# Causal attention stage: one software pipeline over four batches at a time, in sixteen slots, in place of two phases per batch

### What is the reference?

```python
x = x + tanh(g_xattn[0]) * causal_attention(layernorm(x), ctx, ctx, ...)
x = x + tanh(g_ffn[0])   * ternary_ffn(layernorm(x), ...)
x = x + tanh(g_xattn[1]) * relative_position_attention(layernorm(x), ctx, ctx, ...)
x = x + tanh(g_ffn[1])   * mixture_of_experts(layernorm(x), ...)
```

```python
query, key, value = q @ w_q + b_q, k @ w_k + b_k, v @ w_v + b_v      # 16 heads of 16 features
scores = where(causal_mask, -inf, einsum('bhqd,bhkd->bhqk', query, key))
attn = softmax(scores, axis=-1)
data = einsum('bhqk,bhkd->bhqd', attn, value)
return data.transpose(1, 0, 2, 3).reshape(B, S, -1) @ w_o + b_o
```

### What does the change do?

The diff touches `causal_attention` only; the other three stages stay as they are.

- `run` becomes a Python loop over i = -4 to 16, fully unrolled. An iteration works on up to five batches: the maxima of batch i+1 (`max_of`), exponentials and weighting of i (`exp_of`), the reads of the packed parts of i+2 (`read`), the nine projections of i+3 (`fill`), the loading, moments and normalising of i+4 (`norm`), and the tail of i-1 (`tail`).
- An iteration has sixteen slots. Maxima chunk c is in slot c, exponential chunk c in slot c+3 (`LAG`), the fills in slots 0, 1, 2, 3, 5, 6, 8, 9, 12, the moments in slot 9, normalising in 13, the maxima's transposes and the shift in 12, the tail's four PE steps in slots 2, 4, 7 and 10, the weighings in slots 6, 9, 12 and 15.
- PSUM: maxima and exponentials get two banks each (`ps_max`, `ps_exp`); in return `ps_av` and `ps_t` have one bank each instead of two.
- Exponential chunks are ordered by groups of four heads: two chunks of the first key tile, one of the second (`exp_chunk`), so that a group can be weighed after every third chunk.
- `q6` and `k6` become rings of three, `v1` a ring of four; the memsets at the start grow with them.
- SP's order in an iteration: residual loads, all twelve reads (after a wait for the packed parts and for the scores that used the ring's tile last), ctx and x, all six packed parts, output writes, shift rows.
- POOL's order: bias to the residual, four low parts, inverse root.

Its core:

```diff
-        ps_s = [pb(f"ps_s{i}", [P, 512], F32) for i in range(2)]
-        ps_av = [pb(f"ps_av{i}", [P, 512], F32) for i in range(2)]
-        ps_t = [pb(f"ps_t{i}", [P, 512], F32) for i in range(2)]
+        ps_max = [pb(f"ps_max{i}", [P, 512], F32) for i in range(2)]
+        ps_exp = [pb(f"ps_exp{i}", [P, 512], F32) for i in range(2)]
+        ps_av, ps_t = pb("ps_av", [P, 512], F32), pb("ps_t", [P, 512], F32)
...
+        RING, VALUES = 3, 4
+        SLOTS = 16
+        LAG = 3
+        FILL_SLOTS = (0, 1, 2, 3, 5, 6, 8, 9, 12)
+        MOMENTS, NORMAL, SHIFT = 9, 13, 12
+        TURN_0, TURN_1, TURN_Z, PRODUCT_Y = 2, 4, 7, 10
...
+            def step(i, max_of, exp_of, read, fill, norm, tail):          # SP
+                if tail is not None:
+                    sp.wait_ge(out_written, START + 128 * tail)
+                    for k, t, strip in strips:
+                        sp.dma_start(strip, x_mix[tail, k, t]).then_inc(res_loaded, 16)
+                if read is not None:
+                    sp.wait_ge(packed_out, START + 96 * read + 96)
+                    if read >= RING:
+                        sp.wait_ge(rescored, START + (read - RING + 1) * CH)
...
+                if norm is not None:
+                    if fill is not None:
+                        sp.wait_ge(projected, START + FILLS * fill + QK)
+                    sp.dma_start(ctx_in[:], c_rows[norm]).then_inc(ctx_loaded, 16)
+                    sp.dma_start(x_in[:], x_rows[norm]).then_inc(x_loaded, 16)
+                if fill is not None:
+                    pack_parts(fill, 0)
+                    pack_parts(fill, 1)
+                if tail is not None:
+                    sp.wait_ge(out_ready, START + tail + 1)
...
+            def step(i, max_of, exp_of, read, fill, norm, tail):          # PE
+                for s in range(SLOTS):
+                    if max_of is not None and s < CH:
+                        find_max(max_of, s)
+                    if max_of is not None and s == SHIFT:
+                        pe.wait_ge(maxed, START + max_of * CH + CH)
+                        if tail is not None:
+                            pe.wait_ge(out_ready, START + tail + 1)
...
+                    if fill is not None and fill_at(s) is not None:
+                        project(fill, fill_at(s))
+                    if exp_of is not None and 0 <= s - LAG < CH:
+                        score(exp_of, s - LAG)
+                    if exp_of is not None and s >= 6 and s % 3 == 0:
+                        weigh(exp_of, s // 3 - 2)
...
```

More of the change, by code:

```diff
@@ L149, in causal_attention, with run, fill_at, max_chunk @@
         rows_of = lambda part: part.rearrange("(e d h) t -> d e (h t)", e=ND, d=DH)
[L151 to L161, removed]
+        def run(step):
+            for i in range(-4, B + 1):
+                step(i, max_of=i + 1 if 0 <= i + 1 < B else None, exp_of=i if 0 <= i < B else None,
+                     read=i + 2 if 0 <= i + 2 < B else None, fill=i + 3 if 0 <= i + 3 < B else None,
+                     norm=i + 4 if 0 <= i + 4 < B else None, tail=i - 1 if i >= 1 else None)
+        def fill_at(s):
+            return FILL_SLOTS.index(s) if s in FILL_SLOTS else None
+        def max_chunk(c):
+            return (0, 4, 4 * c) if c < 4 else (1, 2, 2 * (c - 4))
+        def exp_chunk(c):
+            g, k = divmod(c, 3)
+            return (0, 2, 4 * g + 2 * k) if k < 2 else (1, 4, 4 * g)
         @block.sync
@@ L198, in step @@
[L198 to L214, removed]
+                        sp.dma_start(q6[max_of % RING][PR + n:PR + n + 1, :, :], part[:]).then_inc(shift_set, 16)
+            run(step)
             sp.wait_ge(out_written, START + 128 * B)
@@ L301, in project @@
                     dve.wait_ge(projected, START + b * FILLS + f + 1)
-                    dve.tensor_tensor(v1[par][:, :, :, 0:DH],
+                    if b >= VALUES:
+                        dve.wait_ge(weighed, START + 2 * (b - VALUES) + 2)
+                    dve.tensor_tensor(v1[b % VALUES][:, :, :, 0:DH],
                                       bank[:].rearrange("p (t h d) -> p t h d", t=NT, h=H),
                                       bcast(bv[:], NT).rearrange("p t (h d) -> p t h d", h=H), ALU.add).then_inc(v_ready, 1)
[L306 to L313, removed]
-                                          AX.X, ALU.max).then_inc(maxed, 1)
[L315 to L336, removed]
-                        tile = ps_t[1 - t][:].rearrange("p (h c) -> p h c", c=32)
@@ L408, in _, with project @@
+            run(step)
         @block.tensor
         def _(pe):
-            def project(b, par, f):
-                out = ps_proj[(par + f) % 2]
+            def project(b, f):
+                out = ps_proj[(b + f) % 2]
                 if f < QK:
@@ L538, in _ @@
             pe.wait_ge(folded, START + 7)
-            run(pe, step)
+            run(step)
     nc.clear_and_free_semaphores(sems)
```

316 lines of the change are left out of this document (167 added, 149 removed).

### What does the profiler show before the change?

How to read it: one execution, slowest core, us unless ns; L and a number is a source line. 1 busy time by engine, 2 the same in 40 slices (tenths; PEclk the granted TensorE clock), 3 DMA queues, 4 the chain that set the end, 5 groups by cost and what they waited for, 6 DMA issues and landing times. The chain is left out here.

```text
span 2623.7 us, 54622 instructions
## 1 busy us (share of the span) xinstructions
PE 1866.5 (71%) x22307; PEld 1389.7 (53%) x22308; DVE 1286.0 (49%) x2422; ACT 823.7 (31%) x1484; POOL 561.4 (21%) x519
## 2 busy tenths in 40 slices
PE   4777777776477456898888889788657647667764
PEld 3545554543376334676766667566435525445543
DVE  4444544442677315676666666666447741111113
ACT  2333333322222132433444444234225531111110
POOL 1111111110000110100110210001010027888880
PEclk8888889888688775887887888787866659899895
DMA  4454445442211343223223321411012126556566
GB/s 91 89 99 85 82 94 104 81 85 50 83 58 62 123 90 76 62 51 66 68 64 70 78 66 38 78 28 33 23 57 79 64 72 136 115 129 127 129 115 198
DMA packets 234029, 216.37 MB, mean 82 GB/s; under 512 B 62724, under 2 KB 212718, under 8 KB 233312
## 3 DMA queue, kind: packets, MB, share of 16 engines
q1 hardware_dynamic: 200224, 179.01, 29.0%
q0 software_dynamic: 24576, 27.05, 6.2%
q10 hardware_dynamic: 9024, 7.35, 0.9%
HBM read 147.08 MB, written 72.45 MB: 84 GB/s over the span
## 5 line engine op out<-in xcount | busy, mean ns | idle before, releaser
L1233 DVE TENSOR_TENSOR r_score<-r_ps_s,r_score 128x512 f32<-128x512 f32 x256 | 172.8, 689 | 66.1 <-PE r_ps_s L1483 62.3
L2039 DVE TENSOR_TENSOR e_hT<-e_sil,e_ps_gu 128x256 f32<-128x256 f32 x64 | 26.9, 421 | 324.3 <-ACT e_sil L2061 196.9
L1212 DVE TENSOR_TENSOR r_score<-r_score,r_ps_t 128x1024 f32<-128x1024 f32 x128 | 154.6, 1218 | 47.8 <-PE r_ps_t L1463 45.8
L1323 ACT ACTIVATE r_score<-r_ps_s 128x512 f32<-128x512 f32 x256 | 145.7, 612 | 100.0 <-PE r_ps_s L1452 98.8
L1452 PE MATMUL r_ps_s<-r_q,r_rk 96*128 96x64 bf16 x2048 | 148.7, 236 | 26.8 <-ACT r_score L1323 13.4
L1452 PEld LDWEIGHTS r_ps_s<-r_q,r_rk 96*128 96x128 bf16 x2048 | 128.2, 119 | 55.2 <-ACT r_score L1323 24.7
L2068 ACT ACTIVATE e_y<-e_ps_y,e_rows 128x256 f32<-128x256 f32 x128 | 53.6, 470 | 327.2 <-DMA base_scratch<-e_y,k_token 163.4
L2000 POOL DMA_INDIRECT e_rows<-rows_w_scratch,k_token x128 | 134.9, 1054 | 96.6 <-DVE e_h_last L2027 57.7
L313 DVE TENSOR_REDUCE a_row_max<-a_ps_s 128x2 f32<-128x512 f32 (+1 forms) x192 | 127.4, 685 | 56.9 <-PE a_ps_s L478 51.6
L1483 PE MATMUL r_ps_s<-r_q,r_k 96*128 96x64 bf16 x2048 | 115.7, 203 | 45.7 <-DMA r_k<-parts_scratch 30.9
L1310 ACT ACTIVATE r_score<-r_score 128x1024 f32<-128x1024 f32 x128 | 136.7, 1080 | 24.6 <-DVE r_score L1212 24.0
(11 more groups left out here) (297 smaller groups left out, 4248.8 us busy)
## 6 DMA issues: line engine op xcount, KB each, us to landing
a_q<-parts_scratch SPq DMA_DIRECT2D x96, 128.0 KB, 4.1
a_k<-parts_scratch SPq DMA_DIRECT2D x96, 128.0 KB, 4.2
r_q<-parts_scratch SPq DMA_DIRECT2D x96, 128.0 KB, 3.1
e_wg<-in_L_ffn_expert_wg SPq DMA_DIRECT2D x64, 128.0 KB
e_wu<-in_L_ffn_expert_wu SPq DMA_DIRECT2D x64, 128.0 KB
e_wd<-in_L_ffn_expert_wd SPq DMA_DIRECT2D x64, 128.0 KB
r_k<-parts_scratch SPq DMA_DIRECT2D x4, 1536.0 KB, 14.3
rows_w_scratch<-m_row SPq DMA_DIRECT2D x8, 640.0 KB, 3.2
```

The source lines that it names most:

```text
L1212: dve.tensor_tensor(part, part, bcast(ps_t[m % 2][:], NT), ALU.add).then_inc(shifted, 1)
L1233: dve.tensor_tensor(part, ps_s[c % 2][:].rearrange("p (c e q) -> p c q e", c=4, e=2), part, ALU.add).then_inc(added, 1)
L1323: act.activation(by_query[1 - par][:, c // 8, :, q0:q0 + 8, :], ps_s[c % 2][:].rearrange("p (q c e) -> p c q e", c=HC, e=2), ACT.Copy).the ...
```

### How fast was the old version?

| | us |
|---|---|
| median of 3 timed runs | 2617.09 |
| lowest and highest | 2615.79, 2618.28 |
| profiled execution: its span, first to last instruction | 2623.7 |

### Did it help?

The edit saved 5.5% of the run time.

| | us |
|---|---|
| changed kernel, median of 4 runs | 2472.32 (2466.02 to 2476.7) |
| kernel before, median of 4 runs | 2617.12 (2615.79 to 2618.28) |
| ratio, 95% interval | 0.9448 [0.9429, 0.9466] |
| forecast | 2430, range 2404 to 2485 |
| profiled execution of the changed kernel: its time, its span | 2468.03, 2466.0 |

The change saves 144.8 us; the forecast said 187.3. The direction, the mechanism and the new bound were right, and the saving was put 42.5 us too high.

The account below looks back on a forecast made before the run. Latency-bound before; after, SP's queue loop through late x bounds an iteration: 25.8 us plus 0.7 for the clock, 26.5. Twelve iterations and the frame end the stage at 465.9 instead of 653.2: 2617.1 - 187.3 = 2429.8, given as 2430, range 2404 to 2485.

Parts of the forecast that it names:

- Latency-bound, phases idle each other: Causal attention before: 37.3 us per batch, no engine full; DVE waits 11.9 us, ACT 6.2, each idle through the other's phase.
- PE's work and order at full clock: PE's new iteration: 22.1 us of unchanged work plus 2.4 of waits, 24.5 us.
- The three waits named: PE waits in the new iteration: 0.2 us in slot 2, 1.1 in slot 15, 1.0 in slot 12.
- rival 1: Reads aren't the bound, x comes in time, PE's order sets the iteration at 24.5 us: 2406 us, chance 0.12.
- the frame: Stage's start and end: slot 12 of iteration 0 at 80.7 us, iterations 13 to 15 18.5, 16.7, 17, last tail 15.2 plus 0.8.
- The queue's loop: SP's loop from output sum to output sum, through reads, x and moments: 24.7 us, 25.8 with semaphore gaps.
- the reads: Twelve reads of queries and keys, 1.57 MB, in SP's loop: 9.8 to 12.2 us, taken as 10.5.
- The clock: PE's clock may halve after waiting for late x in slot 12, in some iterations, not most: 0.7 us per iteration.
- rival 2: Coupled queues, long reads beside pack writes, half-clock stretches: 31 us an iteration (28 to 36), 2484 us, chance 0.31.
- The other three stages are not touched: Rest of the launch: no change in time, so the whole saving is the causal attention stage's 187.3 us.
- Break-even at 42.1 us: Iteration time in the changed stage above which the change would be slower, from a stage of 148 + 12 T.
- rivals 1, 3 and 4: 3: PE needs its busy 28.6 us, 2484 to 2540, chance 0.03; 4: clock stays half, total 2658, chance 0.04.

Follow-up runs that it names:

- e4: The changed kernel with the exponentials' lag at 15 slots instead of 3, and 28 slots, so they no longer lie beside the maxima: 2548.95 us, ratio 0.9722.
- e1: The changed kernel with SP issuing the loads of ctx and x in front of the twelve reads instead of behind them: 2424.84 us, ratio 0.9236.
- e2: The changed kernel with the moments in slot 12 instead of 9 and normalising in slot 15 instead of 13: 2429.28 us, ratio 0.9266.
- e10: The changed kernel with 10 needless matmuls (2.1 us) on PE in front of its wait in slot 12: 2466.05 us, ratio 0.9415.
- e5: The changed kernel with packed writes of 8 rows instead of 128 from batch 3 on, reads taking old parts: 2476.91 us, ratio 0.945.
- e9: The changed kernel with SP waiting for x's landing before it issues the six packed writes: 2475.17 us, ratio 0.9466.
- e3: The kernel before with its hardware loop over pairs of batches written out, nothing else: 2628.98 us, ratio 1.0035.

### Why the prediction came out as it did

- **Latency-bound, phases idle each other: right.** e4 gives it a price of 77 us in the changed kernel.
- **PE's work and order at full clock, 22.1 + 2.4 = 24.5: right to 0.7 us.** (The three waits named add up to 2.3.) e1 shows 23.8, with the waits in the two main places named, and both a little shorter. By it alone the time is 2425, above rival 1's 2406 by the frame and the later stages below.
- **The queue's loop is the bound, through x, the moments and the output sum: right**, by e1 and e2. **Its size was wrong**: 24.7, taken as 25.8 with gaps. In the loop of e10 shown above: writes 3.6 (forecast 3.57), shift rows 1.2 (1.1), residual loads 4.9 (3.86), from the first read's issue to the moments 14.9 (13.5), moments to output sum 2.6 (2.7): 27.2. Over e10's ten loops between 112 and 384 us, of 26.1 to 28.7 us, the five are 3.9, 1.4, 4.1, 15.1 and 2.7, so the residual loads' extra 1.0 us is of that one loop, and the term that is too small in all ten is the reads, by 1.6 us in the mean; the other four together are some 0.8 over, less than the 1.1 taken for gaps.
- **The failed choice is the reads**: "I take 10.5, nearer to the first, since no packed writes share the new reads". The new reads do have writes beside them, but e5 and e9 show that these don't matter; the long end (2 x 6.1, with 1.06, 1.7 and 0.2 that is 15.2 to x) was the true size. The rows ahead of the forecast already said so: the keys' window is 5.9 us for six reads, so 11.8 for twelve. The forecast's 9.8 came from dividing their bytes by that window's 160 GB/s; but 160 GB/s for 5.9 us are 0.94 MB, and six reads are 0.79, so the rate holds other transfers (ctx and x were issued in that window). The reads alone run at 130 GB/s (e9's window above), and 1.57 MB at that are 12.1 us.
- **The clock: named, half right.** It does fall in PE's wait in slot 12, in five of the eleven iterations rather than in few: in the waits of 4.4 to 6.8 us, and not in or behind the six of 0.6 to 2.1. No stretch of transposes stands in front of these waits. The cost of 0.7 us that I took lies between the 0.4 and 1.0 by difference of profiles, but no run tells it from nothing. The rule of the Trainium skill cited in the forecast (TensorE: Matmul & The Clock Gate, "A second HAM failure mode: psum-queue depth-cycling"), that cycling through PSUM banks with small idles makes the clock swing to half, is not what e1 shows: four banks are cycled for the scores, PE waits 0.60 and 0.73 us, and the clock is 1.00.
- **The frame was 12 us too short.** Slot 12 of iteration 0 is at 84.6 (80.7), iterations 13 and 14 took 20.4 and 18.6 (18.5 and 16.7), and from the last slot 12 to the stage's end it is 37.2 (33.0).
- **"The other three stages are not touched", "unrolled loops take away only the queue's register moves": this failed.** The rest of the launch was 8.1 us longer in the first pair of profiles and 16.7 in the second, and unrolling alone costs about 9 us.
- **The range held by rival 2, and in part by luck.** Its long reads and its stretches at half clock came, its reason for the reads (the pack writes) did not, and its iterations of 28 to 36 us did not either: 27.5 and 28.1 are its lowest edge. The time reached its ground through the frame and the rest of the launch, of which it says nothing.

The sum of the misses by the first profile: 187.3 - 165.8 = 21.5 in the stage (about 10 from the twelve iterations, which took 326.7 us and not 317, and 12 the frame), 8.1 in the rest. The remaining 12.9 of the 42.5 lie between profiles and timed medians: the profiled span of before was 6.6 above its median, that of after 6.3 below, both inside the scatter that repeated runs show. Break-even at 42.1 us was never near; rivals 1, 3 and 4 didn't happen.

### What carries over to other kernels?

In a software pipeline with in-order queues, write out the loop of every queue, not only of the compute engines, from the event that lets it start to the same event one iteration on; a load issued at the queue's end and consumed in front of that event closes the loop, and either issuing it first or consuming it later takes it out (47 and 43 us here, by two small edits). Where a transfer's duration in the old trace has two readings, take the longer for the sum unless a run has excluded it, and take a rate only from a window in which nothing else moves. And when PE stands for several us, count the work behind it at the lower clock too.

### What did the runs show of the hardware?

- In waits of PE of 4.4 to 6.8 us the granted clock fell to 0.50 (changed kernel); needless matmuls in front of the wait (2.1 us of them, e10) held its mean at 0.99 instead of 0.93, with no loss of time and no gain clear of the noise.
- The clock stayed at 1.00 through iterations of 23.8 us with two waits of 0.6 and 0.7 us.
- Twelve reads of 128 KB back to back hold the DMA engines at 1.07 of full share at only 130 GB/s (e9), ctx and x behind them at 1.02 and 295 GB/s (changed kernel), and removing most of 0.8 MB of writes beside them shortens nothing (e5: x after 8.1 us, 7.8 with the writes).
- Writing out a hardware loop in one stage cost about 9 us of the launch (e3). Another stage, which starts 230 us after the end of the first, is 5 to 15 us longer in the profiles shown with the first written out; PE's stalls without a visible releaser rose there from 4 to 7 or 8.
